# Reordering the engines' steps in a fused graph network: edge sort, propagation round two, first attention layer

### What does this kernel compute?

```python
# layer 0: the filter of each edge
W = ssp(e_ji_basis @ fw1.T + fb1) @ fw2.T + fb2        # ssp(x) = softplus(x) - log 2
# layer 1: three rounds over the edges (vals = edge_weight)
for _ in range(LAYERS):
    h = segment_sum(vals[:, None] * h[col], row)
    h = h / maximum(sqrt(sum(h * h)), EPS)
    acc = acc + h
# layer 2: attention with 4 heads of 64 channels; the edges and one own loop per node
e = leaky(a_src[src] + a_dst[dst])
e_exp = exp(e - segment_max(e, dst)[dst])
out = segment_sum(h[src] * (e_exp / segment_sum(e_exp, dst)[dst]), dst)
out = relu(out + bias); out = out / maximum(norm(out), 1e-12)
...
x = _layernorm(x + layer(x), axis=-1)                   # after each of the four
```

### Which lines change?

It changes the order in which the engines take their steps in three places, adds one group of lag to some, and gives the turned scores of the attention layer a second bank. No arithmetic is changed. In the sort phase `hidden`, `filters`, the softplus and what follows have one step more of lag, and `pre` and `log` have four buffers; the node steps in the same passes have one step more as well. In round two TensorE looks up places ahead of the mask matmul, VectorE's order is masks, mark, squares, pick, and ScalarE's scale has lag 8. In the attention layer the lists of TensorE, ScalarE and VectorE are reordered and `ps_max` has two banks.

```diff
--- before.py
+++ after.py
@@ -800,7 +800,7 @@
         self.c, self.s = c, signals(c, "ef_")
         s, sb = self.s, lambda m, shape, dt=F32: c.sb("ef_" + m, shape, dt, ctx=ctx)
         self.ea, self.eaT = sb("ea", [P, 4, 2, BASIS]), sb("eaT", [BASIS, 2, 256])
-        self.pre, self.log, self.soft = (sb(m, [P, 2, 2, 256]) for m in ("pre", "log", "soft"))
+        self.pre, self.log, self.soft = (sb(m, [P, n, 2, 256]) for m, n in (("pre", 4), ("log", 4), ("soft", 2)))
         self.filt = sb("filt", [P, 4, 2, D])
         self.ps_t, self.ps_z, self.ps_f = (c.ps("ef_ps" + m, [P, 2, 256], ctx=ctx) for m in "tzf")
         self.got, self.stored = ([s(f"{m}{u}") for u in range(4)] for m in ("got", "stored"))
@@ -852,11 +852,11 @@
         act.activation(self.eaT[:, t.slot(2), :], self.ps_t[0:BASIS, 0, :], ACT.Copy).then_inc(s("eaT_sb"), 1)
 
     def softplus_act(self, act, t):
-        s, c, u = self.s, self.c, t.slot(2)
+        s, c, u = self.s, self.c, t.slot(4)
         pre, log = self.pre[:, u, :, :], self.log[:, u, :, :]
         act.wait_ge(s("hidden"), t.g + 1)
-        if not t.early(2):
-            act.wait_ge(s("soft"), t.g - 1)
+        if not t.early(4):
+            act.wait_ge(s("soft"), t.g - 3)
         for f in range(2):
             last = act.activation(pre[:, f, :], self.ps_z[:, f, :], ACT.Identity, bias=c.fb1[:, f:f + 1])
         last.then_inc(s("pre"), 1)
@@ -868,11 +868,11 @@
         act.activation(log, log, ACT.Ln, bias=c.consts[:, 4:5], scale=0.5).then_inc(s("log"), 1)
 
     def softplus_dve(self, dve, t):
-        s, u = self.s, t.slot(2)
+        s, u, v = self.s, t.slot(2), t.slot(4)
         dve.wait_ge(s("log"), t.g + 1)
         if not t.early(2):
             dve.wait_ge(s("filter"), t.g - 1)
-        dve.scalar_tensor_tensor(out=self.soft[:, u, :, :], in0=self.pre[:, u, :, :], scalar=0.0, in1=self.log[:, u, :, :],
+        dve.scalar_tensor_tensor(out=self.soft[:, u, :, :], in0=self.pre[:, v, :, :], scalar=0.0, in1=self.log[:, v, :, :],
                                  op0=ALU.max, op1=ALU.add).then_inc(s("soft"), 1)
 
     def add_bias(self, dve, t):
@@ -987,7 +987,7 @@
                     s1.reload(sp, final)
                 weave(sp, unit(p, 0, lambda t: ef.load(sp, t)) + node(p, 0, lambda t: n1.load(sp, t)) +
                       [(0, GROUPS - 2, 1, 2, lambda t: p.load_rows(sp, t))] +
-                      node(p, 1, lambda t: n1.store(sp, t)) + unit(p, 3, lambda t: ef.store(sp, t)))
+                      node(p, 2, lambda t: n1.store(sp, t)) + unit(p, 4, lambda t: ef.store(sp, t)))
             d1.reload(sp, final)
             for u in range(4):
                 sp.wait_ge(n1.stored[u], 16 * len(range(u, NG, 4)))
@@ -1019,8 +1019,8 @@
                 weave(dve, [(0, GROUPS, 1, 0, lambda t: p.mark(dve, t)), (1, GROUPS, 1, 0, lambda t: p.positions(dve, t))] +
                       ([(lead, 1, 1, 0, lambda t: counter.split_digits(dve))] if counter is d1 else []) +
                       ([(lead, GROUPS, 1, 0, lambda t: counter.count_hot(dve, t))] if counter else []) +
-                      unit(p, 1, lambda t: ef.softplus_dve(dve, t)) + unit(p, 2, lambda t: ef.add_bias(dve, t)) +
-                      node(p, 1, lambda t: n1.shift_rows(dve, t)) + node(p, 0, lambda t: n1.statistics(dve, t)))
+                      unit(p, 2, lambda t: ef.softplus_dve(dve, t)) + unit(p, 3, lambda t: ef.add_bias(dve, t)) +
+                      node(p, 2, lambda t: n1.shift_rows(dve, t)) + node(p, 1, lambda t: n1.statistics(dve, t)))
 
         @block.tensor
         def _(pe):
@@ -1043,7 +1043,7 @@
                     counter.open_counts(pe)
                 weave(pe, halves(0, lambda t, h: p.rank_step(pe, t, h)) + unit(p, 0, lambda t: ef.turn(pe, t)) +
                       (halves(8 if counter is d1 else 0, lambda t, h: counter.count(pe, t, h)) if counter else []) +
-                      unit(p, 0, lambda t: ef.hidden(pe, t)) + unit(p, 1, lambda t: ef.filters(pe, t)))
+                      unit(p, 1, lambda t: ef.hidden(pe, t)) + unit(p, 2, lambda t: ef.filters(pe, t)))
                 if counter:
                     place_counts(counter)
 
@@ -1052,8 +1052,8 @@
             log_exp_tables(nc, act)
             for p in order:
                 if p in nodes or p in units:
-                    weave(act, unit(p, 0, lambda t: ef.copy(act, t)) + node(p, 1, lambda t: n1.apply(act, t)) +
-                          node(p, 0, lambda t: n1.scale(act, t)) + unit(p, 0, lambda t: ef.softplus_act(act, t)))
+                    weave(act, unit(p, 0, lambda t: ef.copy(act, t)) + node(p, 2, lambda t: n1.apply(act, t)) +
+                          node(p, 1, lambda t: n1.scale(act, t)) + unit(p, 1, lambda t: ef.softplus_act(act, t)))
 
 
 def cosine_phase(c):
@@ -1606,8 +1606,8 @@
                 weave(pe, [(1, GROUPS, 1, 0, inside), (0, GROUPS, 1, 0, lambda t: counter.count(pe, t))], 12)
                 counter.close(pe)
             elif n == 2:
-                weave(pe, [(0, GROUPS, 1, 0, lambda t: finder.rows(pe, t)), (5, GROUPS, 1, 0, inside),
-                           (1, GROUPS, 1, 0, lambda t: finder.look(pe, t))], 4)
+                weave(pe, [(0, GROUPS, 1, 0, lambda t: finder.rows(pe, t)), (1, GROUPS, 1, 0, lambda t: finder.look(pe, t)),
+                           (5, GROUPS, 1, 0, inside)], 4)
             else:
                 weave(pe, [(1, GROUPS, 1, 0, inside)], 12)
 
@@ -1658,7 +1658,7 @@
                 for k in range(K4):
                     last = act.activation(h[:, v, k, :], total[:, v, k, :], ACT.Copy, scale=rn[:, u, k:k + 1])
                 last.then_inc(s("h_own"), 1)
-            lags = (2, 6, 7) if n == 2 else (0, 3, 4)
+            lags = (2, 6, 8) if n == 2 else (0, 3, 4)
             weave(act, ([(0, GROUPS, 1, 0, lambda t: finder.copy(act, t))] if n == 2 else []) +
                   [(x, GROUPS, 1, 0, fn) for x, fn in zip(lags, (places, totals, scale))] +
                   ([(5, GROUPS, 1, 0, places_last)] if n == 3 else []), 4 if n == 2 else 12)
@@ -1710,8 +1710,8 @@
                 counter.tabulate(dve)
             elif n == 2:
                 finder.split(dve)
-                weave(dve, [(0, GROUPS, 1, 0, lambda t: finder.mark(dve, t)), (1, GROUPS, 1, 0, lambda t: finder.pick(dve, t)),
-                            (4, GROUPS, 1, 0, masks), (7, GROUPS, 1, 0, squares)], 4)
+                weave(dve, [(4, GROUPS, 1, 0, masks), (0, GROUPS, 1, 0, lambda t: finder.mark(dve, t)), (7, GROUPS, 1, 0, squares),
+                            (1, GROUPS, 1, 0, lambda t: finder.pick(dve, t))], 4)
             else:
                 skewed(dve, GROUPS, [(0, masks), (3, squares), (4, add_old)])
 
@@ -1959,7 +1959,8 @@
         ss, rn, guarded = (sb(n, [P, 2, K4]) for n in ("ss", "rn", "guarded"))
         work, work_n = sb("work", [P, K4]), sb("work_n", [P, K4])
         ps_acc = c.ps("l2_ps_acc", [P, 4, 512], ctx=ctx)
-        ps_max, ps_back, spare = (c.ps("l2_ps_" + n, [P, 512], ctx=ctx) for n in ("max", "back", "spare"))
+        ps_max = c.ps("l2_ps_max", [P, 2, 512], ctx=ctx)
+        ps_back, spare = (c.ps("l2_ps_" + n, [P, 512], ctx=ctx) for n in ("back", "spare"))
         back = ps_back[:, 0:K4 * H].rearrange("p (k h) -> p k h", k=K4)
         head_of = ps_back[:, 256:256 + H]
         own_h, own_src, own_dst = own[:, :, :, HALF:HALF + D], own[:, :, :, HALF + D:HALF + D + H], own[:, :, :, HALF + D + H:HALF + D + 2 * H]
@@ -2015,9 +2016,10 @@
         def _(pe):
             def scores_across(t):
                 pe.wait_ge(s("esc"), t.g + 1)
-                pe.wait_ge(s("run_max"), t.g)
+                if not t.early(2):
+                    pe.wait_ge(s("run_max"), t.g - 1)
                 for k in range(K4):
-                    last = pe.matmul(ps_max[0:H, k * P:(k + 1) * P], esc[:, t.slot(2), k, :], c.ident[:, :], start=True, stop=True)
+                    last = pe.matmul(ps_max[0:H, t.slot(2), k * P:(k + 1) * P], esc[:, t.slot(2), k, :], c.ident[:, :], start=True, stop=True)
                 last.then_inc(s("escT"), 1)
 
             def maxima_back(t):
@@ -2048,8 +2050,8 @@
 
             def fill(t):
                 keep_warm(pe, c, spare, 4)
-            weave(pe, [stage(3, inside), stage(3, across, 0), stage(0, scores_across), stage(3, across, 1), stage(1, maxima_back),
-                       stage(3, across, 2), stage(3, fill), stage(3, across, 3), stage(3, fill)])
+            weave(pe, [stage(3, inside), stage(3, across, 0), stage(3, fill), stage(3, across, 1), stage(0, scores_across),
+                       stage(3, across, 2), stage(3, fill), stage(3, across, 3), stage(1, maxima_back)])
 
         @block.scalar
         def _(act):
@@ -2111,9 +2113,9 @@
             def apply(t):
                 v, u = t.slot(4), t.slot(2)
                 row_apply_act(act, y[:, v], y[:, v], off[:, u], rs[:, u], s, "b", t.g, "y_done")
```

(12 more changed lines are left out.)

### What did one profiled run look like?

One profiled execution on the slowest core, in us unless ns is written; L12 is line 12 of the kernel. 1 busy time (PEld: TensorE's weight loads), 2 busy tenths in 40 slices (PEclk: granted clock), 3 DMA queues, 4 the chain that ended last, 5 costly groups with the idle time before them and its releaser, 6 DMA issues. The chain is left out here.

```text
span 7005.9 us, 85506 instructions
## 1 busy us (share of the span) xinstructions
PE 4428.5 (63%) x17854; PEld 2899.6 (41%) x17854; DVE 4670.3 (67%) x15966; ACT 2953.6 (42%) x7609; POOL 4226.9 (60%) x3928
## 2 busy tenths in 40 slices
PE   5469674326888866566422238777756666568886
PEld 3347452115666644444211124444434333334443
DVE  7768775655666657555433338888868888857776
ACT  1236363322333326333322237777734444534443
POOL 3667364546777757543488854544466666577775
PEclk7779897557888878766655557887765555588886
DMA  2442347774333327433466647666654444233332
GB/s 72 128 73 67 75 126 181 255 215 125 122 118 119 123 68 244 134 101 98 128 143 143 144 121 264 261 257 260 260 204 121 125 124 124 83 103 109 108 108 70
DMA packets 762312, 999.08 MB, mean 143 GB/s; under 512 B 353702, under 2 KB 561776, under 8 KB 749437
## 3 DMA queue, kind: packets, MB, share of 16 engines
q1 hardware_dynamic: 581916, 647.65, 29.4%
q0 software_dynamic: 180064, 348.06, 18.1%
HBM read 571.34 MB, written 480.27 MB: 150 GB/s over the span
## 5 line engine op out<-in xcount | busy, mean ns | idle before, releaser
L1601 PE MATMUL l_acc<-l_x,l_same 128*128 128x256 f32 x1200 | 487.4, 576 | 736.6 <-DMA l_x<-h_rows,l_at 480.3
L1601 PEld LDWEIGHTS l_acc<-l_x,l_same 128*128 128x128 f32 x1200 | 333.8, 292 | 855.7 <-issue 400.7
L1526 POOL DMA_INDIRECT l_x<-h_rows,l_at x400 | 436.3, 1091 | 345.1 <-ACT l_at L1632 231.1
L1935 PE MATMUL n_prod<-wg,n_xT 128*128 128x264 f32 x1568 | 619.8, 533 | 0.0
L1860 POOL TENSOR_SCALAR n_h<-n_rec 128x1024 f32<-128x1024 f32 x98 | 275.2, 2808 | 523.5 <-ACT n_rec L1884 427.3
L760 PE MATMUL so_rank<-so_hot,ltri 128*128 128x256 bf16 x800 | 272.3, 340 | 469.1 <-DVE so_hot L658 463.9
L552 DVE BATCH_NORM_STATS2 n_stats<-n_x 128x6 f32<-128x256 f32 x1176 | 412.7, 413 | 44.1 <-DMA n_x<-a_rows 36.5
L1198 PE MATMUL l_pa<-w3T,l_soft 128*128 128x256 f32 x800 | 299.1, 554 | 167.8 <-DVE l_soft L1266 167.8
L1935 PEld LDWEIGHTS n_prod<-wg,n_xT 128*128 128x128 f32 x1568 | 352.1, 248 | 114.7 <-issue 33.6
L1130 POOL DMA_INDIRECT l_xs<-x_in,l_at x200 | 274.6, 1373 | 141.4 <-ACT l_at L1225 83.8
L1536 POOL DMA_INDIRECT a_rows<-l_h,l_at_last x200 | 320.0, 1600 | 60.9 <-issue 60.6
(11 more groups left out here) (451 smaller groups left out, 14651.6 us busy)
## 6 DMA issues: line engine op xcount, KB each, us to landing
x_rows<-n_rec SPq DMA_DIRECT2D x98, 1056.0 KB, 5.9
h_rows<-l_h SPq DMA_DIRECT2D x100, 512.0 KB, 3.4
l_old<-h_rows SPq DMA_DIRECT2D x100, 512.0 KB, 5.2
n_x<-x_in SPq DMA_DIRECT2D x98, 512.0 KB, 5.4
a_rows<-n_y SPq DMA_DIRECT2D x98, 512.0 KB, 4.6
n_x<-a_rows SPq DMA_DIRECT2D x98, 512.0 KB, 4.0
x_rows<-n_x SPq DMA_DIRECT2D x98, 512.0 KB
out<-n_y SPq DMA_DIRECT2D x98, 512.0 KB, 6.1
```

The costliest lines, as they stand in the source:

```text
L1526: pool.indirect_dma_start(x[:, u, k, :], None, table[:, :], bass.IndirectOffsetOnAxis(ap=at[:, u, k:k + 1], axis=0), bounds_check=rows - 1 ...
L1601: last = pe.matmul(acc[:, t.slot(accs), k, :], same[:, t.slot(4), k, :], x[:, t.slot(4), k, :], start=True, stop=True)
L1935: last = pe.matmul(prod[:, k, 0:HALF], xT[:, u, f, k * P:(k + 1) * P], c.wg[:, f, :], start=False, stop=(f == 1))
```

### How fast was the old version?

| what | value |
|---|---|
| median of three runs | 7026.24 us (6998.19 to 7033.41) |
| profiled execution, its own time | 7007.67 us |
| profiled execution, span | 7005.9 us |
| TensorE matmul busy | 4428.5 us (63%) |
| VectorE busy | 4670.3 us (67%) |
| ScalarE busy | 2953.6 us (42%) |
| GpSimd busy | 4226.9 us (60%) |
| DMA, mean over the span | 143 GB/s |

### Did it help?

Run time went down by 6.5%.

The kernel after takes 6554.32 us (median of four runs, 6547.39 to 6565.96) against 7012.22 us for the kernel before beside it: a ratio of 0.935, with an interval of 0.9311 to 0.9388. That is 458 us less, where 246 were forecast (7026 to 6780), and it lies outside the range of 6700 to 6880.

The account below looks back on a forecast made before the run. Engines waiting for each other in fixed order, not work, were taken to bind the reordered loops. Round two 130, attention layer 88 and second sorting pass of the sources 30 sum to 248 us off 7026: 6780 us predicted, range 6700 to 6880.

Parts of the forecast that it names:

- waits in fixed order, not work, bind these loops: All reordered loops: engines waiting for each other in fixed order set the time; 248 us off 7026 in sum.
- the second pass of the sources: Sort: one more lag hides the filter's chain, so a group goes from 6.7 to 6.1 us: 30 us.
- the last pass: Sort, last pass of the destinations: claimed to be DMA-bound, so given no gain.
- the first pass: Sort, the pass with the counting: claimed to have TensorE nearly full, so given no gain.
- the loop that set the period: Round two: scale's lag 8 and squares ahead of the pick cut VectorE's 2.8 us a group wait for the row copy.
- the lookup now runs ahead of the big matmuls: Round two, TensorE's list: stated beside VectorE's wait of 1.8 us a group for the lookup; no separate gain given.
- TensorE as the next bound: Round two: after the change TensorE binds at 7.3 us a group with gaps, 2.7 x 48 = 130 us.
- The base of 10.0 us a group: Round two before the change: a group takes 10.0 us, from 42 groups in 420 us.
- the exponential ahead of the fall: Attention layer, ScalarE: the new order ends VectorE's wait of 2.3 us of 17.8; VectorE could reach 15.5 us.
- GpSimd's 12 transfers: Attention layer: at 1.02 + 0.31 us they need 15.9 us a group; taken as 16.0, saving 88 us.
- The fear that the maxima's return: Attention layer, slower case: VectorE waits 3 us a group for it, 150 us, others give 70 back: about 7106 us.

### Why was the prediction wrong: the loads of the first layer norm and the loop of round two?

**The outcome and its two causes.** The kernel went from 7012 to 6554 us, 458 less, where 246 were forecast (from a median of 7026). Two things made up most of it. The extra lag of the first layer norm's steps, put in alone, took 165 us off (ratio 0.9766, 0.9739 to 0.9794), 132 of them in the sort; the forecast gave it nothing. VectorE's new order in round two, put in alone, took 199 us off (ratio 0.9716, 0.9681 to 0.9751), where 130 were forecast for all the edits of round two. The filter's lag alone took 42 off, and the attention layer, which had no run of its own, is 73 us shorter in the traces. Added up, that is 479 us for 458 measured; the parts need not add exactly, and the intervals of the two largest reach some 20 and 25 us to either side.

**The direction and the idea** (waits in fixed order, not work, bind these loops) were right: VectorE's busy time is 4670.3 us before and 4670.1 after.

**The sort: the step that failed worst.** The sort has four passes: one for the destinations, two for the sources, and a last one for the destinations. The forecast gave 30 us, all in the second pass of the sources, and nothing to the last pass, which it called DMA-bound. The DMA engines' share there was 0.74, at 251 GB/s, and that was no limit: with the lag alone the same pass ran at a share of 0.93 and 304 GB/s, and went from 403.6 to 342.7 us; the first pass, with half the DMA load (0.43), went from 314.3 to 265.2. The cause was in VectorE's waits, on which the forecast said nothing for these passes: VectorE added a constant to rows whose load was issued in the same step, and stood waiting for them. Over the whole run of the kernel before:

```profile
  DVE n_x L913 <- DMA n_x<-x_in: 226.6, 69, 27.9
```

With the lag alone this is 91.0 us, and 90.4 with the whole change; in the five other partial kernels, which lack the lag, it is 225 to 238. The sorting steps stand in the same list of VectorE, so GpSimd's scatters waited as well (117.2 us for the places in the last pass, 46.9 with the lag). In the second pass of the sources, where the forecast had its 30 us, the whole change brought 20.4, and in the first 10.4; the filter's lag alone brought 14 and 9 there. The forecast gave the first pass nothing, as TensorE was nearly full in it; 0.2 us a group was still to be had.

**Round two: the wrong loop, and then two sizes.** The forecast said that the scale's lag of 8, with the squares ahead of the pick, cut the loop that set the period: squares, scale, row copy, mark. The lag alone changed nothing that can be measured (ratio 0.9984, 0.9964 to 1.0003): the mark's wait fell from 121.0 us to 1.8 and the pick's rose from 92.3 to 197.0 (all over the whole run), while a step in the dense part of the round took 10.2 us as before. The loop that set these 10.2 us was masks, mask matmul, lookup, pick, and the next masks. Both new lists open it, and each part did what that loop says: over the whole round the lookup ahead of the matmul alone gave 7.7 us a group instead of 9.4, held by the scale's loop (the mark's wait is 121.1 us there, as before), and VectorE's order alone 5.4. The forecast did say that the lookup now runs ahead of the big matmuls, but gave it no weight of its own, and gave none to the masks ahead of the pick.

**TensorE as the next bound** was the second miss of that term. The forecast set 7.3 us from TensorE's 6.5 us of busy time a group, measured at a granted clock of 0.69. After the change the granted clock in round two is 0.96 and TensorE is busy for 187 of 257 us, 4.0 us a group: the same matmuls of the lookup have a median of 273 ns instead of 421. The work had looked long because TensorE, with gaps in its work, ran much of it at the lower of its two levels, 1.2 GHz: the lookup's matmuls start 0.21 us apart at that level and 0.11 at the upper one, 2.4 GHz, and both spacings stand within one step of the kernel before. The Trainium skill, "TensorE: Matmul & The Clock Gate", Part 1, says that the clock is set by how busy the engine has been of late; that agrees with this trace, where the clock rose as the gaps went. What bounds round two now is GpSimd: in 220 us of its middle, 170 us of gathers and 50 of issue leave no time over, and four gathers of 1.05 us with 0.30 us of issue each are the 5.4 us of a group. The base of 10.0 us a group was sound for the dense part, where a step takes 10.2; over the whole round, with its shorter first and last steps, it is 461.6 / 49 = 9.4. So the term was (10.0 - 7.3) x 48 = 130 us, and (9.4 - 5.4) x 49 = 198 measured.

**The attention layer: mechanism borne out by the traces, size a little off.** The forecast said that the exponential ahead of the fall (a factor for what is carried from one group to the next) frees VectorE of a 2.3 us wait, and that GpSimd's 12 transfers then bind at 16.0 us: 88 us. The stage went from 17.77 to 16.28 us a group, 73 us. VectorE's wait for the exponential (90.5 us in 750 before) is gone and TensorE's for the maxima (236.6) nearly so, and VectorE waits for the gathered rows instead (29.2 us in 700). GpSimd is in a transfer or issuing one for 686 of 700 us, where before it was for 629 of 750; that it is the bound is read from this, and no run tested it. The target was short because GpSimd's transfers took longer in the faster loop: 1.12 us each (602.7 us for 536) where it had been 1.02 (553.7 for 542). Twelve of them with 0.30 us of issue each make 17.0 us, and the dense steps of the layer take 17.1, down from 18.6. Which of the reordered lists or the second bank brought it was not tried alone. The fear that the maxima's return, now last on TensorE, would hold VectorE back did not come true: no wait of VectorE's for it is in the list.

**What is left open.** The second pass of the node steps, behind round three, whose code is the same, takes 961 us in the profile before and 937 after. In the profiles of the six partial kernels it takes 936 and 943 us in the two with an edit in the sort and 970 to 988 in the four with one in round two; round two likewise takes 452 us instead of 462 with only the layer norm's lag changed. One profile each can't tell scatter from cause; some 24 us of the difference are in it. It also means that the filter's lag alone, timed at 42 us (ratio 0.994, 0.9916 to 0.9964), shows only 23 us in the two passes that it acts on.

### What carries over to other kernels?

When engines run fixed lists with lags, write down the loop that closes on itself (who waits for whom, from a step of one group to the same step of the next) and check that its lengths add up to the period before calling a wait the cause: here the larger of two waits could be removed alone without any gain that can be measured, as the other took it over. A step that uses a load issued in its own iteration should have a lag, even beside a busy DMA: a mean share of 0.74 was no proof of a DMA limit here, but went with requests that came late. A change that only reorders or lags steps is worth running in its parts. And TensorE's busy time in a stage with gaps may be largely a figure at its lower clock (6.5 us a group here at a granted clock of 0.69, 4.0 at 0.96), so it can overstate what that engine would need in a dense one.

### What did the runs show of the hardware?

- TensorE's granted clock in round two was 0.69 to 0.70 with the old order and with the scale's lag alone, 0.86 with its own order alone, and 0.96 to 0.99 with VectorE's order, though it does the same matmuls in each: the median of a lookup's matmul was 0.42 us before and 0.27 after.
- The DMA engines carried 251 GB/s in the last sorting pass before and 304 with the layer norm's lag alone, for the same transfers.
- GpSimd's gathers and scatters in the attention layer took 1.02 us each before and 1.12 after, when the loop around them was shorter and nothing of them was changed. Most of it is in the gathers of a group's own rows, 0.99 us before and 1.27 after; those of the edges' other ends went from 1.07 to 1.04. Whether VectorE's higher share (0.81 to 0.88 of the time) or the traffic of DMA (126 to 137 GB/s) slows them no run here shows.
